# Rotary q and k in a fused feed-forward and attention kernel: from TensorE transposes after the rotation to products that come out transposed, placed by DMAs

**Profiler page.** The page is one execution under the profiler, slowest core; times in us unless marked ns, Lnnn a source line. Parts: engine busy times, 40 slices in busy tenths (PEclk is TensorE's granted clock), DMA queues, the critical chain, the costliest instruction groups (busy, mean ns, idle before and its releaser), DMA issues.

```text
span 602.8 us, 13310 instructions
## 1 busy us (share of the span) xinstructions
PE 572.0 (95%) x4230; PEld 531.9 (88%) x4230; DVE 494.9 (82%) x1410; ACT 386.1 (64%) x1021; POOL 361.9 (60%) x322
## 2 busy tenths in 40 slices
PE   6889988999999999999999999999999999878997
PEld 4777777999989999899989999899998999767887
DVE  4879887989789987999879986999879897898642
ACT  4544992499626993489715994379824996279711
POOL 1747764577637673586746775486645766476423
PEclk8989999999999999999999999999999999999999
DMA  7500000000000000000000000000000000000000
GB/s 246 181 15 1 1 2 17 2 2 21 1 17 0 0 17 17 0 0 0 17 17 0 0 17 0 17 0 0 17 17 0 0 0 0 17 2 1 1 18 19
DMA packets 7208, 10.60 MB, mean 18 GB/s; under 512 B 656, under 2 KB 5136, under 8 KB 7184
## 3 DMA queue, kind: packets, MB, share of 16 engines
q1 hardware_dynamic: 7184, 10.29, 5.3%
HBM read 8.19 MB, written 2.10 MB: 17 GB/s over the span
## 4 chain that ended last, share of the span: by engine, by line
PE 66%; DVE 9%; ACT 9%; issue 8%; POOL 6%; DMA 2%; SPq 1%; POOLq 0%; DVEq 0%; ACTq 0%
PE bank L796 46%; PE bank L805 9%; PE bank L883 5%; ACT probs L429 4%; PE bank L861 3%; PE bank L857 2%; DVE xn L579 2%; DVE rope_s L624 2%; POOL hid_lo L313 1%; DMA x_in<-in_x 1%; POOL probs L304 1%; POOL o_t_lo L323 1%; ACT o_sums L441 1%; DVE q_t L600 1%; DVE stats L536 1%
## 5 line engine op out<-in xcount | busy, mean ns | idle before, releaser
L429 ACT ACTIVATE probs<-probs,neg_max 128x128 f32<-128x128 f32 (+1 forms) x256 | 112.9, 448 | 0.2
L304 POOL TENSOR_TENSOR probs<-probs,inv_sum 128x512 f32<-128x512 f32 (+1 forms) x64 | 93.7, 1466 | 31.7 <-DVE inv_sum L660 31.5
L313 POOL TENSOR_TENSOR hid_lo<-hid,hid_hi 128x512 fp32r<-128x512 f32 x64 | 84.1, 1313 | 32.0 <-ACT hid_hi L464 31.8
L796 PE MATMUL bank<-xf_t_hi,gate_hi 128*128 128x256 f32 x256 | 75.0, 293 | 5.9 <-issue 3.1
L796 PE MATMUL bank<-down_hi,hid_hi 128*128 128x256 f32 x256 | 73.6, 288 | 1.0 <-POOL hid_lo L313 1.0
L796 PE MATMUL bank<-xf_t_hi,up_hi 128*128 128x256 f32 x256 | 74.6, 291 | 0.0
L323 POOL TENSOR_TENSOR o_t_lo<-o_sums,o_t_hi 128x512 fp32r<-128x512 f32 x32 | 41.4, 1293 | 53.7 <-ACT o_t_hi L448 53.7
L796 PE MATMUL bank<-down_hi,hid_lo 128*128 128x256 f32 x256 | 72.3, 283 | 0.0
L796 PE MATMUL bank<-down_lo,hid_hi 128*128 128x256 f32 x256 | 72.3, 282 | 0.0
L796 PE MATMUL bank<-xf_t_hi,up_lo 128*128 128x256 f32 x256 | 72.1, 282 | 0.0
L796 PE MATMUL bank<-xf_t_hi,gate_lo 128*128 128x256 f32 x256 | 72.0, 281 | 0.0
(11 more groups left out here) (105 smaller groups left out, 1865.5 us busy)
## 6 DMA issues: line engine op xcount, KB each, us to landing
x_in<-in_x SPq DMA_DIRECT2D x7, 256.0 KB, 2.7
out<-y_out SPq DMA_DIRECT2D x7, 256.0 KB, 2.2
probs<-in_w_qkv SPq DMA_DIRECT2D x4, 384.0 KB, 3.4
probs<-in_w_gate SPq DMA_DIRECT2D x2, 512.0 KB, 6.6
probs<-in_w_up SPq DMA_DIRECT2D x2, 512.0 KB, 6.9
probs<-in_w_down SPq DMA_DIRECT2D x2, 512.0 KB, 4.9
probs<-in_w_out SPq DMA_DIRECT2D x2, 512.0 KB, 5.4
x<-in_x SPq DMA_DIRECT2D x1, 256.0 KB, 2.8
```

The lines of the kernel that those rows point to most:

```text
L304: nc.gpsimd.tensor_tensor(part, part, inv_sum[:, slot].unsqueeze(2).broadcast_to([P, GROUP, keys]), ALU.mult).then_inc(p_done, 1)
L313: nc.gpsimd.tensor_tensor(hid_lo[:, slot].rearrange("p c n -> p (c n)"), hid[:, slot], hid_hi[:, slot].rearrange("p c n -> p (c n)").bitca ...
L429: last = nc.scalar.activation(part, part, ACT.Exp, bias=neg_max[:, slot, g:g + 1], scale=-1.0, accum_out=row_sum[:, slot, g:g + 1])
L796: last = nc.tensor.matmul(dst, a[x], b[y], start=start and i == 0, stop=stop and i == 2, skip_group_check=shared)
```

**Timings so far.**

| what | value |
|---|---|
| median of the runs | 605.05 us |
| the profiled execution: its own time, its span | 604.62 us, 602.8 us |
| TensorE matmuls, share of the span | 95% (572.0 us) |
| VectorE, ScalarE, GpSimd | 82%, 64%, 60% |
| TensorE in the chain that ended last | 66% of the span |
| VectorE, 128x512 from PSUM (L683), mean | 0.685 us |
| ScalarE, 128x512 from PSUM (L456), mean | 0.595 us |
| GpSimd, 128x512 (L313), mean | 1.313 us |
| granted TensorE clock after the first 90 us | 1.00 of full |

**Computes.**

```python
x = x + 0.5 * ffn(layernorm(x))      # silu(x @ w_gate.T) * (x @ w_up.T) @ w_down.T, 1024 hidden
x = x + attn(layernorm(x))
x = x + 0.5 * ffn(layernorm(x))      # the same weights

def attn(x):                          # 16 query heads, 4 key/value heads, 64 features each
    x_n = x / max(norm(x), 1e-12) * 256 ** 0.5 * gamma
    q, k, v = split(x_n @ w_qkv)      # 1024 + 256 + 256 columns
    q = q * cos + rotate_half(q) * sin        # rotary embedding; rotate_half swaps the two
    k = k * cos + rotate_half(k) * sin        # halves of 32 features and negates one
    sim = causal(q @ k.T / 8)         # query head h uses key head h % 4
    return softmax(sim) @ v @ w_out
```

**Patch.** In the loop, `qk` multiplies with the weights stationary, so that features come out on the partitions and rows along the free axis; the columns of `w_qkv` are reordered on the host so that the two rotary halves lie in two halves of a bank. VectorE multiplies, GpSimd adds, ScalarE copies the high part and VectorE (first two jobs) or GpSimd (the other three) subtracts for the low part. DMAs between two places in SBUF then bring q and k to the partitions that the score products want, six for each of the four key heads. v has its own product (`value_rows`). Opening and ending keep the transposes, with the columns in the new order. Everywhere ScalarE writes the normalised rows, with a shift that VectorE works out. Six warming matmuls stand in the opening instead of three, and the order of jobs changes on every engine.

```diff
-TRANSPOSES = dict(opening=22, turn=21, ending=20)
+TRANSPOSES = dict(opening=22, turn=15, ending=20)
+QK_JOBS = 1 + KV_HEADS
+FIRST = 2
-        Q_BANKS, S_BANKS, Y_BANKS, T_BANKS = (0, 1, 4), (0, 1), (0, 1), (2, 3)
+        Q_BANKS, S_BANKS, Y_BANKS, T_BANKS, V_BANK = (0, 1, 4, 0, 1), (0, 1), (0, 1), (2, 3), 4
# SyncE
+            def k_restack(j):
+                sp.wait_ge(first_lo, turn.at(first_lo, FIRST * c["K"] + 1))
+                for s in range(2):
+                    halves = rotated_k[DH // 2 * j:DH // 2 * j + DH // 2, s:s + 2].bitcast(F32)
+                    sp.dma_start(k_t[:, j, s].bitcast(F32), halves.rearrange("p s h n -> p (s h) n")
+                                     ).then_inc(k_in[j], 16)
+            def q_restack(j):
+                if j == 0:
+                    sp.wait_ge(first_lo, turn.at(first_lo, FIRST * c["K"] + 2))
+                else:
+                    sp.wait_ge(rot_lo, turn.at(rot_lo, (QK_JOBS - FIRST) * c["K"] + j))
+                for g in range(GROUP):
+                    halves = rotation(1 + j)[DH // 2 * g:DH // 2 * g + DH // 2].bitcast(F32)
+                    sp.dma_start(q_t[:, j, g].bitcast(F32), halves.rearrange("p s h n -> p (s h) n")
+                                 ).then_inc(q_in[j], 16)
+            for turn.now in range(1, BATCH - 1):
+                k_restack(0), q_restack(0), k_restack(1), q_restack(1), k_restack(2), q_restack(2), k_restack(3)
+                q_restack(3), x_load(), y_store()
# GpSimd
+                nc.gpsimd.tensor_tensor(to[:, 0], c_part[:, 0], s_part[:, 1], ALU.subtract)
+                nc.gpsimd.tensor_tensor(to[:, 1], c_part[:, 1], s_part[:, 0], ALU.add).then_inc(rope_sum, 1)
# ScalarE
+            def normal_rows(src, unit=False):
+                act.wait_ge(shift_set, turn.at(shift_set, c["LN"] + 1))
+                rstd = factor if unit else power_out[:, 0]
+                for t in range(NT):
+                    last = nc.scalar.activation(xn[:, t], src[:, t], ACT.Identity, bias=shift[:, t:t + 1],
+                                                scale=rstd[:, t:t + 1])
+                nc.scalar.activation(hi, lo.bitcast(F32), ACT.Copy).then_inc(rot_hi, 1)
# VectorE
-                for t in range(NT):
-                    last = nc.vector.tensor_scalar(xn[:, t], src[:, t], mean_var[:, t, 0:1], rstd[:, t:t + 1],
-                                                   ALU.subtract, ALU.mult)
+                nc.vector.tensor_tensor(shift[:], less_mean[:], rstd, ALU.mult).then_inc(shift_set, 1)
+                for s, part in enumerate((rope_c, rope_s)):
+                    last = nc.vector.tensor_tensor(part[:, c["Q"] % 2], src,
+                                                   rope_sb[:, s].unsqueeze(1).broadcast_to([P, 2, SEQ]), ALU.mult)
# TensorE
+            def qk(i):
...
+                elif i > 2:
+                    pe.wait_ge(rope_mul, turn.at(rope_mul, c["Q"] - 2))
+                first = (HEADS if i == 0 else GROUP * (i - 1)) * DH
+                for h in range(2):
+                    cols = slice(first + h * P, first + h * P + P)
+                    for k in range(KC):
+                        last = product(bank[Q_BANKS[i]][:, h * SEQ:h * SEQ + SEQ], [w[:, k, cols] for w in qkv_w],
+                                       [x[:, k] for x in xa_t], k == 0, k == KC - 1)
+            def value_rows():
+                for t in range(NT):
+                    for k in range(KC):
+                        last = product(bank[V_BANK][:, t * width:t * width + width],
+                                       [x[:, k, t * P:t * P + P] for x in xa_t],
+                                       [w[:, k, QKV - width:QKV] for w in qkv_w], k == 0, k == KC - 1)
             def scores(pair):
-                pe.wait_ge(t_lo, turn.at(t_lo, c[f"qk{t}"]))
+                if turn.now is None:
+                    pe.wait_ge(t_lo, turn.at(t_lo, c[f"qk{t}"]))
+                else:
+                    pe.wait_ge(k_in[j], turn.at(k_in[j], 16 * 2))
+                    pe.wait_ge(q_in[j], turn.at(q_in[j], 16 * GROUP))
             with pe.Fori(1, BATCH - 1) as turn.now:
-                qkv(0, 0), qkv(0, 1), qkv(0, 2), qkv(1, 0), x_transposes("ff"), q_transposes("turn", 0, 0)
-                qkv(1, 1), gate(), q_transposes("turn", 0, 2), up(), q_transposes("turn", 0, 1), gate(), qkv(1, 2)
-                up(), scores(0), q_transposes("turn", 1, 0), gate(), scores(1), down(), scores(0), up(), scores(1)
...
-                values(7), projection(0, 1), x_transposes("xa"), projection(1, 0), down(), projection(1, 1)
+                qk(0), qk(1), qk(2), qk(3), x_transposes("ff"), qk(4), value_rows(), gate(), up(), gate(), up()
+                gate(), scores(0), scores(1), up(), down(), scores(0), gate(), scores(1), up(), x_transposes("ff")
...
+                down(), values(7), projection(0, 1), down(), x_transposes("xa"), projection(1, 0), projection(1, 1)
```

More of the change, by code:

```diff
@@ L30, in key_blocks @@
     return n // KV_HEADS + 1
-TRANSPOSES = dict(opening=22, turn=21, ending=20)
-TILE0_DONE = dict(opening=(5, 6, 7), turn=(2, 4, 3), ending=(1, 2, 3))
+TRANSPOSES = dict(opening=22, turn=15, ending=20)
+TILE0_DONE = dict(opening=(5, 6, 7), ending=(1, 2, 3))
+ROW_JOBS = 3
+QK_JOBS = 1 + KV_HEADS
+FIRST = 2
 class Turn:
@@ L124, in build @@
         hid_lo = sb("hid_lo", [P, 2, 2, SEQ], F32R)
-        q_rot = sb("q_rot", [P, 2, 8 * DH])
-        k_rot = sb("k_rot", [P, KV_HEADS, 2, DH])
-        q_t = sb("q_t", [P, NT, HEADS, P], F32R)
+        q_t = sb("q_t", [P, KV_HEADS, GROUP, SEQ], F32R)
         k_t = sb("k_t", [P, KV_HEADS, 2, SEQ], F32R)
         v_halves = sb("v_halves", [P, NT, KV_HEADS, 2 * DH], F32R)
+        with nc.sbuf_tensor("rotated", [P, KV_HEADS, 2, 2, SEQ], F32R) as rotated:
+            pass
         probs = sb("probs", [P, 4, GROUP, SEQ])
+        with nc.sbuf_tensor("rotated_k", [P, 3, 2, SEQ], F32R) as rotated_k:
+            pass
+        with nc.sbuf_tensor("q_rot", [P, 2, GROUP, 2, DH], F32) as q_rot:
+            with nc.sbuf_tensor("k_rot", [P, KV_HEADS, 2, DH], F32) as k_rot:
+                pass
+        sb("under_rotated_k", [P, 2, 2, SEQ])
+        o_sums = sb("o_sums", [P, GROUP * P])
         neg_max = sb("neg_max", [P, 4, GROUP])
@@ L135, in build @@
         inv_sum = sb("inv_sum", [P, 4, GROUP])
-        with nc.sbuf_tensor("rope_c", [P, 2, 8, DH], F32) as rope_c:
-            with nc.sbuf_tensor("rope_s", [P, 2, 8, DH], F32) as rope_s:
+        with nc.sbuf_tensor("rope_c", [P, 2, 2, SEQ], F32) as rope_c:
+            with nc.sbuf_tensor("rope_s", [P, 2, 2, SEQ], F32) as rope_s:
                 pass
@@ L234, in _ @@
[L234 to L244, removed]
@@ L246, in _, with x_load, last_store, y_store @@
+            def x_load():
+                if turn.now is None or turn.now < BATCH - 2:
+                    sp.wait_ge(d_used, turn.at(d_used, 2 if turn.now is None else 3))
+                    sp.dma_start(x_in[:], rows(x, 2 if turn.now is None else turn.now + 2)).then_inc(x_loaded, 16)
+            def last_store(t):
                 sp.wait_ge(tile_out, turn.at(tile_out, t + 1))
                 sp.dma_start(rows(out, BATCH - 1)[:, t], y_out[:, t]).then_inc(x_sent, 16)
+            def y_store(m=None):
+                sp.wait_ge(d_used, turn.at(d_used, 4 if m is None else BATCH + 1 + m))
+                sp.dma_start(rows(out, turn.now - 1 if m is None else m), y_out[:]).then_inc(x_sent, 16)
@@ L248, in _ @@
+            x_load()
+            before = dict(c)
+            for turn.now in range(1, BATCH - 1):
+                c.update(before)
+                k_restack(0), q_restack(0), k_restack(1), q_restack(1), k_restack(2), q_restack(2), k_restack(3)
+                q_restack(3), x_load(), y_store()
+            turn.now = None
+            c["K"] = BATCH - 1
+            y_store(BATCH - 2), last_store(0), last_store(1)
             sp.wait_ge(x_sent, turn.at(x_sent, 16 + 16 * (BATCH + 1)))
@@ L267, in powers @@
                 pool.wait_ge(ln_var, turn.at(ln_var, c["LN"] + 1))
+                if c["LN"]:
+                    pool.wait_ge(xn_ready, turn.at(xn_ready, c["LN"]))
                 nc.gpsimd.tensor_tensor(power_out[:], power_in[:], exponent[:], ALU.pow
@@ L270, in powers, with rope_add, row_add @@
                 c["LN"] += 1
-            def rope_add(part, t, i):
+            def rope_add(i):
+                c_part, s_part = rope_c[:, c["Q"] % 2], rope_s[:, c["Q"] % 2]
+                pool.wait_ge(rope_mul, turn.at(rope_mul, c["Q"] + 1))
+                pool.wait_ge(t_ready, turn.at(t_ready, c["T0"]))
+                to = rotation(i)[:, 1].bitcast(F32)
+                nc.gpsimd.tensor_tensor(to[:, 0], c_part[:, 0], s_part[:, 1], ALU.subtract)
+                nc.gpsimd.tensor_tensor(to[:, 1], c_part[:, 1], s_part[:, 0], ALU.add).then_inc(rope_sum, 1)
+                c["Q"] += 1
+            def row_add(part, t, i):
                 slot = c["Q"] % 2
@@ L277, in rope_add, with rope_lo @@
```

(143 more changed lines are left out.)

301 lines of the change are left out of this document (146 added, 155 removed).

**Forecast.** The prediction took TensorE, busy for 72.60 of 73 us, to bound the loop. From 605 us it took 15.5 for removed transposes and added 1.5 for new waits: 591 us, 582 to 602 in 8 cases of 10.

**After the run.** Change in run time: -1.7%.

The changed kernel takes 594.44 us (median of four runs, 593.91 to 596.15) against 605.2 us before (median of four runs, one more than at first): a ratio of 0.983, 95% interval 0.981 to 0.985, so 10.8 us less. The profiled execution took 594.24 us, its span is 592.4 us.

The account below looks back on a forecast made before the run.

Parts of the forecast that it names:

- That TensorE alone sets the time, and VectorE has 11 us to spare: In the loop: TensorE, busy for 72.60 of 73 us, sets the time; VectorE has 11 us to spare, GpSimd 29 us.
- what leaves TensorE's order leaves the time: In the loop: work taken out of TensorE's order shortens the time, unless a new wait takes it back.
- That ScalarE's rows only add a wait: At the turn's head: transposes of the normalised rows now wait for ScalarE too, within 1 to 2 us for all new waits.
- 0.43 us a group, 15.5 us in all: In the loop: each removed group of four transposes saves 0.43 us; six groups save 2.6 us a turn, 15.5 us in all.
- That the products cost the same: In the loop: 36 matmuls of 512 columns become 72 of 256 columns, about 8.5 us either way.
- Opening and ending as before, 1 to 2 us of new waits: Outside the loop about no change; short new waits at the turn's head cost 1 to 2 us in all.
- That the transfers overlap and land within some 4 us, in time: Before a turn's first scores: the first head's six transfers, if they overlap, land within some 4 us, in time.
- The other side, 637 us, by transfers in series: In every turn: six transfers in series at some 2.5 us delay the first scores about 8 us; slower had chance 0.13.

**Why the prediction was right, and by which sum.**

The main cause of the measured 10.8 us: six groups of transposes a turn left TensorE, whose order ends last in the loop. With six groups put back into the changed kernel, unread, the time rose by 12.55 us, from 594.44 to 606.99 us, and the turn from 67.4 to 69.5 us, its old length; in the profile the loop grew by 11.4 us, as much as the change had taken off it. But TensorE's relief alone did not bring the time: with three quarters of the transposes taken out of the old kernel and nothing else, it still took 601.4 of 604.8 us. What let more of it through, as far as the runs show, is that VectorE was relieved by 8.8 us a turn in the same change: short transposes gained another 0.58 us a turn once VectorE's subtractions were cut, and the changed kernel lost 1.09 us a turn with the normalised rows back on VectorE. The new order of jobs, which came with the change, was not tried by itself.

- **That TensorE alone sets the time, and VectorE has 11 us to spare.** This step failed, though the forecast held. It was read from busy shares (72.60 of 73 us against 61.88). In the old kernel 1.9 us a turn taken from TensorE gave 0.56 us, since VectorE's jobs, in their fixed order, came late at single points. With VectorE's subtractions cut as well the time fell to 597.8 us; with them cut alone it stayed at 604.8 us. So TensorE did end last, with VectorE just behind. The prediction's logic, "what leaves TensorE's order leaves the time", was saved by a part of the change that it left out of the sum, and to that extent the forecast was lucky.
- **That ScalarE's rows only add a wait.** This was the missing term. With the rows written by VectorE again the changed kernel took 603.9 us, 9.4 us more. Of these, 5.3 us are the loop's in the profile: twice a turn TensorE waited for VectorE, 0.48 and 0.66 us, behind the rows. The remaining 4 us lie in the opening and the ending. In the opening TensorE waited 3.6 us for VectorE's rows where it had waited 1.0 us for ScalarE's, and the granted clock was 0.50 from 44.3 to 51.1 us; how the 4 us divide is open, because profiles of kernels with the same opening begin the loop's work up to 3.6 us apart (ScalarE's copy before the loop at 97.71 and at 101.31 us).
- **0.43 us a group, 15.5 us in all.** As a net term it was mis-sized: put back, a group costs 0.35 us of a turn, 12.6 us over six turns instead of 15.5 us. As a delay it was right: each group put back held up the matmuls behind it by 0.34 to 0.45 us, 2.5 us a turn, of which 0.4 us came back in the rest of the turn. So not all that leaves TensorE's order leaves the time. The changed kernel also has two waits of 0.3 us a turn (by its weight loads) for VectorE's gate product, in a run of gate and up products that had had transposes and products of q and k between them; they stayed when the groups were put back, so they are not where the missing 0.08 us a group went.
- **That the products cost the same.** Right: summed from start to start in TensorE's timeline, the products of q, k and v take about 9.05 us of a steady turn after and 9.15 us before.
- **Opening and ending as before, 1 to 2 us of new waits.** The size was right, the place not: the five steady turns gained 2.1 us each, as much as six groups at 0.35 us. In the profiles the opening lost 1.4 us and the first turn 1.2 us against the others. In the first turn TensorE waits 0.69 us for the transfers: the last one for the second key head landed 4.0 us after its issue, where the median is 2.7 us. In the opening it waits 1.8 us for ScalarE's rows ahead of its last transposes and then works at a granted clock of 0.51 from 96.1 to 99.5 us; before the change it waited 1.6 us for GpSimd there, at the full clock. With openings that differ by up to 3.6 us from profile to profile, the cause of the 1.4 us is open. In sum: -12.6 us for six turns at 2.1 us, +1.2 for the first turn, +1.4 for the opening and -0.3 for the ending are -10.3 us, and the two profiled spans differ by 10.4 us.
- **That the transfers overlap and land within some 4 us, in time.** In time they were, barely; but they are issued one after another, 0.64 us each, and the last of 24 lands 28 us into a turn, where TensorE waited 0.35 us for it in one steady turn.
- **The other side, 637 us, by transfers in series.** The mechanism was real, at a quarter of the price that the prediction gave a transfer (0.64 us to issue, where it had taken the 2.5 us to landing). With 40 issues a turn instead of 24 the kernel took 665.4 us.

The Trainium skill, in "Perfetto Trace Analysis", section "Identifying the Most-Contended Engine", says that the busy share of matmuls is not a good measure of how close one is to the roofline (the most that TensorE could do), because pipelined matmuls look smaller in the trace. In these runs, too, the share told little: it was 99% in the old kernel's turn (69.02 of 69.43 us) and 99% with 18 transposes fewer (68.26 of 68.91 us), though the weight loads of that turn had 1.2 us of new waits.

**What to carry to other kernels.**

When an engine is busy all the time, ask how far behind it the next one stands before counting its savings as time: here VectorE, busy for 87% of a turn in a fixed order of jobs, took some 70% of TensorE's 1.9 us back at a few points. The two reliefs were worth more together (1.14 us a turn) than apart (0.56 and nothing), so test such pairs both ways, best in the same order of work. The small transfers that replaced on-chip work were priced by the number of issues on their queue, 0.64 us each, and the last one to be issued set when they were there.

**What the runs showed of the hardware.**

- A transfer from SBUF to SBUF held SyncE's queue for 0.64 us, at 128 KB as at 64 KB (to half as many partitions), while a 256 KB load of the input held it for 0.38 us. From issue to landing they took 2.7, 2.3 and 2.8 us.
- A group of four transposes held the following matmuls up by 0.43 us, a single transpose by 0.11 us.
- At a granted clock of 0.50 matmuls of 256 columns followed each other in 0.21 us, at 1.00 in 0.12 us. In the run with smaller transfers the clock stood at 0.50 from 299.6 to 303.0 us, after TensorE had waited 9.1 us in four waits within 20 us.
